# Mixture of experts on TensorE: sixteen leading chunks, one spread of the routing weights for eleven chunks, the norm in the same block

**Profiler page.** The page is one execution under the profiler, slowest core; times in us unless marked ns, Lnnn a source line. Parts: engine busy times, 40 slices in busy tenths (PEclk is TensorE's granted clock), DMA queues, the critical chain, the costliest instruction groups (busy, mean ns, idle before and its releaser), DMA issues. The chain is left out here.

```text
span 222.1 us, 3765 instructions; the slowest of 8 cores (217.3 to 222.1 us)
## 1 busy us (share of the span) xinstructions
PE 190.3 (86%) x1300; PEld 150.0 (68%) x1300; DVE 108.5 (49%) x360; ACT 94.6 (43%) x237; POOL 73.6 (33%) x109
## 2 busy tenths in 40 slices
PE   7998899999699997877669999999997799578950
PEld 3754578687487885746569999999974468555630
DVE  3511688789813244028945665566563143431430
ACT  4124212775713346258625555555403256503620
POOL 0002248679981111004925555555810000000000
PEclk9999955799955559699969999999999758766596
DMA  5999995000000000009991000000000000000000
GB/s 124 306 248 269 320 304 140 0 3 6 0 3 0 0 4 0 0 0 283 302 338 73 3 0 1 3 0 0 0 3 1 0 0 4 0 0 0 0 1 31
DMA packets 6231, 15.39 MB, mean 69 GB/s; under 512 B 2800, under 2 KB 4224, under 8 KB 5696
## 3 DMA queue, kind: packets, MB, share of 16 engines
q1 hardware_dynamic: 5776, 15.01, 22.7%
q10 hardware_dynamic: 432, 0.10, 0.3%
HBM read 14.98 MB, written 0.13 MB: 68 GB/s over the span
## 5 line engine op out<-in xcount | busy, mean ns | idle before, releaser
L2536 DVE TENSOR_TENSOR own_TP<-own_TP,own_rb_ps 128x264 f32<-128x264 f32 x44 | 18.9, 429 | 21.7 <-PE own_rb_ps L2562 21.7
L2441 ACT ACTIVATE own_SG<-own_g_ps 128x264 f32<-128x264 f32 x46 | 18.1, 392 | 23.8 <-PE own_g_ps L2375 23.8
L2452 POOL TENSOR_TENSOR own_eWL<-own_W_late,own_eWH 128x256 fp32r<-128x256 f32 x28 | 20.6, 737 | 15.7 <-ACT own_eWH L2432 15.7
L2373 PE MATMUL own_g_ps<-own_Hh,own_eWH 128*128 128x264 f32 x46 | 21.1, 460 | 2.1 <-ACT own_SG L2441 1.5
L2117 PEld LDWEIGHTS own_qk_bank<-own_wU,own_wqk 128*128 128x128 f32 x96 | 16.1, 250 | 6.6 <-issue 4.9
L2117 PE MATMUL own_qk_bank<-own_wU,own_wqk 128*128 128x128 f32 (+1 forms) x96 | 18.2, 338 | 1.4 <-DVE own_S L2192 0.9
L2569 PE MATMUL own_acc<-own_TP,own_W_late 128*128 128x264 f32 x56 | 17.6, 401 | 0.0
L2542 DVE TENSOR_TENSOR own_TP<-own_SG,own_u_ps 128x264 f32<-128x264 f32 x38 | 16.0, 422 | 1.9 <-PE own_u_ps L2375 1.9
L2310 ACT ACTIVATE own_PR<-own_s_bank,own_NM 128x80 f32<-128x80 f32 x48 | 11.7, 326 | 12.4 <-DVE own_NM L2207 12.4
L2238 POOL TENSOR_TENSOR own_S<-own_S,own_cs 128x256 f32<-128x256 f32 x16 | 13.6, 853 | 4.7 <-DVE own_S L2192 4.7
L2562 PE MATMUL own_rb_ps<-own_RT,own_esel 128*128 128x264 f32 x44 | 14.0, 319 | 0.0
(11 more groups left out here) (267 smaller groups left out, 426.5 us busy)
## 6 DMA issues: line engine op xcount, KB each, us to landing
own_W_late<-in_wm SPq DMA_DIRECT2D x1, 3840.0 KB, 20.3
own_eW<-in_wm SPq DMA_DIRECT2D x2, 768.0 KB, 7.1
own_eW<-in_wm SPq DMA_DIRECT2D x1, 1536.0 KB, 12.9
own_W_late<-in_wm SPq DMA_DIRECT2D x1, 1536.0 KB, 8.7
own_wqk<-in_wqk SPq DMA_DIRECT2D x1, 1024.0 KB, 7.2
own_wc<-in_cws SPq DMA_DIRECT2D x1, 768.0 KB, 12.8
own_wv<-in_wv SPq DMA_DIRECT2D x1, 512.0 KB, 9.2
own_wo<-in_wo SPq DMA_DIRECT2D x1, 512.0 KB, 9.8
```

The source lines that it names most:

```text
L2373: nc.tensor.matmul(out, high, moving_high, start=start, stop=False, skip_group_check=True)
L2441: nc.scalar.activation(SG[:, c % 2, :], g_ps[:, c % 2, :], ACT.Silu).then_inc(s_silu, 1)
L2452: nc.gpsimd.tensor_tensor(e.WL[:, c % SPLIT_SLOTS, :, :], loaded(c, slice(0, 2)), e.WH[:, c % SPLIT_SLOTS, :, :], ALU.subtract).then_inc(e ...
L2536: nc.vector.tensor_tensor(TP[:, k % RING, :], TP[:, k % RING, :], rb_ps[:, k % 2, :], ALU.mult).then_inc(s_hh, 1)
```

**Timings so far.**

| what | before |
| --- | --- |
| time, median of 3 runs (lowest to highest) | 226.17 us (225.99 to 226.33) |
| span of the profiled execution, slowest core | 222.1 us (8 cores: 217.3 to 222.1) |
| busy in the span: PE, PEld | 190.3 us (86%), 150.0 us (68%) |
| busy in the span: DVE, ACT, POOL | 108.5 us (49%), 94.6 us (43%), 73.6 us (33%) |
| mean granted TensorE clock of the slowest core | 0.839 |
| norm ahead of the experts, first to last instruction | 93.2 to 98.2 us |
| experts, first gate matmul to the sum into X | 99.4 to 169.0 us |
| VectorE's copy that makes `sel`, at the start (128x5632) | 3.09 us, at 3.88; VectorE's next operations start at 6.89 and 8.06 |

**Task.**

```python
def _L0_ffn_ref(hidden_states, gate_w, gate_bias, Wg, Wu, Wd, Sg, Su, Sd):
    H, I, E, TOP_K, NG, TOPK_GROUP, ROUTED_SCALE = 128, 88, 64, 8, 8, 4, 2.5
    def _route(x, gate_w, gate_bias):
        T = x.shape[0]
        scores = jax.nn.sigmoid(x @ gate_w.T)
        scores_for_choice = scores + gate_bias[None, :]
        grp = scores_for_choice.reshape(T, NG, E // NG)
        group_scores = jnp.sum(jax.lax.top_k(grp, 2)[0], axis=-1)
        _, gidx = jax.lax.top_k(group_scores, TOPK_GROUP)
        gmask = jnp.zeros((T, NG)).at[jnp.arange(T)[:, None], gidx].set(1.0)
        masked = jnp.where(jnp.repeat(gmask, E // NG, axis=1) > 0, scores_for_choice, 0.0)
        _, topk_idx = jax.lax.top_k(masked, TOP_K)
        topk_w = jnp.take_along_axis(scores, topk_idx, axis=1)
        topk_w = topk_w / (jnp.sum(topk_w, axis=-1, keepdims=True) + 1e-20) * ROUTED_SCALE
        return jnp.zeros((T, E)).at[jnp.arange(T)[:, None], topk_idx].add(topk_w)
    def _mlp(x, gw, uw, dw):
        return jax.nn.silu(x @ gw.T) * (x @ uw.T) @ dw.T
    rw = _route(x, gate_w, gate_bias)
    expert_out = jax.vmap(lambda gw_, uw_, dw_: _mlp(x, gw_, uw_, dw_))(Wg, Wu, Wd)
    return jnp.einsum('eth,te->th', expert_out, rw) + _mlp(x, Sg, Su, Sd)   # Sg: 176 rows

# x = L0_attn_seq (2, 1024, 128); sb, cb, gb: this layer's modulation
h = _layernorm(x) * (1 + ca) + sa
x = x + ga * _L0_attn_ref(h, ...)          # 16 heads of 64, segments of 64
h = _layernorm(x) * (1 + cb) + sb
x = x + gb * _L0_ffn_ref(h, ...)
# then a second layer: two Mamba2 scans (forward, backward), and a blockwise MLP
```

**Change tried.** The hidden units are laid out in another order. The experts are put into four teams of 16; a chunk of a team holds 8 rows of each of its 16 experts, so all eleven chunks of a team need the same spread of the routing weights. A spread is now three matmuls of 88 columns on an expanded copy of the weights (`RX`), made once for a team and kept in one of two PSUM banks. The expansion of the first team is VectorE's, that of the other three GpSimd's. The matrix `sel` goes away, with its copy at the start of the kernel and the load of `eye2`. Sixteen chunks instead of eight run ahead of the down products; 18 weight splits instead of 10 are made during the attention, spread over all of it, and the others two chunks ahead instead of four. The gate has three PSUM banks instead of two, the up product two as before, SG four buffers instead of two. Some waits between VectorE's routing steps are dropped or moved. The norm is written into the experts' block, with its last step on VectorE instead of ScalarE, and the sigmoid's table is loaded behind the root.

```diff
-            dve.wait_ge(s_eye, 16)
-            nc.vector.tensor_copy(e.sel[:, :].rearrange("p (e f) -> p e f", f=FF),
-                                  e.eye2[:, :].unsqueeze(2).broadcast_to([P, EXPERTS, FF]))
...
-            for c in range(SPLIT_EARLY):
+            for c in range(SPLIT_SLOTS):
                 pool.wait_ge(e.s_wh, c + 1)
                 nc.gpsimd.tensor_tensor(e.WL[:, c, :, :], e.W[:, c, 0:2, :], e.WH[:, c, :, :], ALU.subtract).then_inc(e.s_wl, 1)
...
-                if U >= 2 and split < SPLIT_EARLY:
+                while split < SPLIT_SLOTS * (U - 1) // (TS * UNITS - 2):
                     act.wait_ge(e.s_w[e.load_of[split]], 16)
                     nc.scalar.activation(e.WH[:, split, :, :], e.W[:, split, 0:2, :], ACT.Copy).then_inc(e.s_wh, 1)
                     split += 1
-            assert split == SPLIT_EARLY
+            assert split == SPLIT_SLOTS
...
-LEAD = 8
-SPLIT_AHEAD = 4
-SPLIT_EARLY = 10
-SPLIT_SLOTS = LEAD + 6
+LEAD = 16
+SPLIT_AHEAD = 2
+SPLIT_SLOTS = LEAD + SPLIT_AHEAD
 EARLY_LOADS, LATE_LOADS = (2, 4, 4, 8), (8, CHUNKS - 26)
+TEAM = 16
+TEAMS = EXPERTS // TEAM
+TEAM_CHUNKS = TEAM * FF // P
+PER_EXPERT = P // TEAM
+GATES, UPS = 3, 2
+SPREAD_AT = tuple(SHARED_CHUNKS + k * TEAM_CHUNKS + 4 for k in range(TEAMS - 1))
...
-    e.sel = sb("esel", [P, EXPERTS * FF], F32R)
...
-        lr_ps = ps("lr_ps", [P, BANK])
-        lg = lr_ps[0:WT, 0:WTILES * EXPERTS].rearrange("p (t e) -> p t e", t=WTILES)
-        rt = lr_ps[:, WTILES * EXPERTS:WTILES * EXPERTS + n]
-        g_ps, u_ps, rb_ps = (ps.banks(k, 2, n) for k in ("g_ps", "u_ps", "rb_ps"))
-        acc = ps("acc", [P, BANK])
-        s_lg, s_sig, s_v, s_route, s_tr, s_rt, s_g, s_u, s_uc, s_silu, s_t, s_rb, s_hh, s_down = (
-            sem("r_" + k) for k in ("lg", "sig", "v", "route", "tr", "rt", "g", "u", "uc", "silu", "t", "rb", "hh", "down"))
-        s_high, s_low = sem("r_high"), sem("r_low")
+        g_ps, u_ps, rb_ps = ps.banks("g_ps", GATES, n), ps.banks("u_ps", UPS, n), ps("rb_ps", [P, 2, BANK])
+        acc, small = ps("acc", [P, BANK]), rb_ps[:, 1, :]
+        lg = small[0:WT, 0:WTILES * EXPERTS].rearrange("p (t e) -> p t e", t=WTILES)
+        d_ps, r_ps, ms_ps = g_ps[:, 0, :], g_ps[:, 1, :], small[0:WT, n:n + WTILES]
...
+        def product_done(c):
+            return (s_early, c + 1) if c < LEAD else (s_late, c - LEAD + 1)
+
+        def team(c):
+            return (c - SHARED_CHUNKS) // TEAM_CHUNKS
+
+        def expand(engine, k):
+            wide = [WT, WTILES, TEAM, PER_EXPERT]
+            return engine.tensor_tensor(RX[:, k, :, :].rearrange("p t (e j) -> p t e j", j=PER_EXPERT),
+                                        SF[:, :, k * TEAM:(k + 1) * TEAM].unsqueeze(3).broadcast_to(wide),
+                                        WR[:, :].unsqueeze(2).unsqueeze(3).broadcast_to(wide), ALU.mult)
...
+            nc.scalar.preload_act_table(ACT.Sqrt)
+            act.wait_ge(s_d, 1)
+            nc.scalar.activation(SQ[:, :], d_ps, ACT.Square).then_inc(s_sq, 1)
+            act.wait_ge(s_ms, 1)
+            nc.scalar.activation(ST[:, :], ms_ps, ACT.Sqrt, bias=g.eps5[0:WT]).then_inc(s_root, 1)
+            nc.scalar.preload_act_table(ACT.Sigmoid)
+            act.wait_ge(s_h, 1)
             nc.scalar.activation(Hh[:, :], w.H[:, :], ACT.Copy).then_inc(s_high, 1)
-            nc.scalar.preload_act_table(ACT.Sigmoid)
             act.wait_ge(s_lg, 1)
             nc.scalar.activation(SC[:, :, :], lg, ACT.Sigmoid).then_inc(s_sig, 1)
             nc.scalar.preload_act_table(ACT.Silu)
 
             def round_weights(c):
                 act.wait_ge(e.s_w[e.load_of[c]], 16)
-                if c >= SPLIT_SLOTS:
-                    act.wait_ge(s_u, c - SPLIT_SLOTS + 1)
+                act.wait_ge(s_u, c - SPLIT_SLOTS + 1)
                 nc.scalar.activation(e.WH[:, c % SPLIT_SLOTS, :, :], loaded(c, slice(0, 2)), ACT.Copy).then_inc(e.s_wh, 1)
 
             for c in range(CHUNKS):
                 if c < LEAD:
                     act.wait_ge(s_u, c + 1)
-                    nc.scalar.activation(TP[:, c, :], u_ps[:, c % 2, :], ACT.Copy).then_inc(s_uc, 1)
+                    nc.scalar.activation(TP[:, c, :], u_ps[:, c % UPS, :], ACT.Copy).then_inc(s_uc, 1)
                 act.wait_ge(s_g, c + 1)
-                if c >= 2:
-                    act.wait_ge(s_t, c - 1)
-                nc.scalar.activation(SG[:, c % 2, :], g_ps[:, c % 2, :], ACT.Silu).then_inc(s_silu, 1)
-                if SPLIT_EARLY <= c + SPLIT_AHEAD < CHUNKS:
+                if c >= SGS:
+                    act.wait_ge(*product_done(c - SGS))
+                nc.scalar.activation(SG[:, c % SGS, :], g_ps[:, c % GATES, :], ACT.Silu).then_inc(s_silu, 1)
+                if SPLIT_SLOTS <= c + SPLIT_AHEAD < CHUNKS:
                     round_weights(c + SPLIT_AHEAD)
-                if c == LEAD:
-                    act.wait_ge(s_tr, 1)
-                    nc.scalar.activation(RT[:, :], rt, ACT.Copy).then_inc(s_rt, 1)
 
         @block.gpsimd
         def _(pool):
 
             for c in range(LEAD):
                 pool.wait_ge(s_silu, c + 1)
-                nc.gpsimd.tensor_tensor(TP[:, c, :], SG[:, c % 2, :], TP[:, c, :], ALU.mult).then_inc(s_t, 1)
-                if c + SPLIT_AHEAD >= SPLIT_EARLY:
-                    rest_of_weights(c + SPLIT_AHEAD)
-            for c in range(max(LEAD + SPLIT_AHEAD, SPLIT_EARLY), CHUNKS):
+                nc.gpsimd.tensor_tensor(TP[:, c, :], SG[:, c % SGS, :], TP[:, c, :], ALU.mult).then_inc(s_early, 1)
+            for c in range(SPLIT_SLOTS, CHUNKS):
                 rest_of_weights(c)
+                k = (c - SPLIT_SLOTS) // 2
+                if (c - SPLIT_SLOTS) % 2 == 0 and 1 <= k < TEAMS:
+                    pool.wait_ge(s_route, 1)
+                    expand(nc.gpsimd, k).then_inc(s_wide, 1)
...
+            dve.wait_ge(s_dc, 1)
+            dve.wait_ge(s_r, 1)
+            nc.vector.tensor_tensor(XN[:, :], D[:, :], r_ps, ALU.mult).then_inc(s_xn, 1)
+            dve.wait_ge(s_xn, 1)
+            nc.vector.tensor_scalar(w.H[:, :], XN[:, :], g.mod[:, 0, 4, 0:1], g.mod[:, 0, 3, 0:1], ALU.mult, ALU.add).then_inc(s_h, 1)
...
-            step(nc.vector.tensor_scalar(WS[:, :], WS[:, :], 1e-20, None, ALU.add))
+            step(nc.vector.tensor_scalar(WS[:, :], WS[:, :], 1e-20, 0.4, ALU.add, ALU.mult))
             step(nc.vector.reciprocal(WR[:, :], WS[:, :]))
-            step(nc.vector.tensor_scalar(WR[:, :], WR[:, :], 2.5, None, ALU.mult))
-            step(nc.vector.tensor_tensor(SF[:, :, :], SF[:, :, :], WR[:, :].unsqueeze(2).broadcast_to(shape), ALU.mult))
-            step(nc.vector.tensor_copy(RH[:, :, :], SF[:, :, :]))
-            nc.vector.tensor_copy(SP[:, :, 0, :], RH[:, :, :])
-            nc.vector.tensor_tensor(SP[:, :, 1, :], SF[:, :, :], RH[:, :, :], ALU.subtract).then_inc(s_route, 1)
-
-            dve.wait_ge(s_t, LEAD)
+            expand(nc.vector, 0).then_inc(s_route, 1)
+
             for c in range(LEAD, CHUNKS + LEAD):
                 k = c - LEAD
                 if SHARED_CHUNKS <= k:
-                    dve.wait_ge(s_rb, k - SHARED_CHUNKS + 1)
-                    dve.wait_ge(s_t, k + 1)
-                    nc.vector.tensor_tensor(TP[:, k % RING, :], TP[:, k % RING, :], rb_ps[:, k % 2, :], ALU.mult).then_inc(s_hh, 1)
+                    dve.wait_ge(s_spread, team(k) + 1)
+                    dve.wait_ge(*product_done(k))
+                    nc.vector.tensor_tensor(TP[:, k % RING, :], TP[:, k % RING, :], rb_ps[:, team(k) % 2, 0:n], ALU.mult).then_inc(s_hh, 1)
                 if c < CHUNKS:
                     dve.wait_ge(s_silu, c + 1)
                     dve.wait_ge(s_u, c + 1)
                     if c >= RING:
                         dve.wait_ge(s_down, c - RING + 1)
-                    nc.vector.tensor_tensor(TP[:, c % RING, :], SG[:, c % 2, :], u_ps[:, c % 2, :], ALU.mult).then_inc(s_t, 1)
+                    nc.vector.tensor_tensor(TP[:, c % RING, :], SG[:, c % SGS, :], u_ps[:, c % UPS, :], ALU.mult).then_inc(s_late, 1)
...
             def gate_up(c):
                 pe.wait_ge(e.s_wl, c + 1)
-                if c >= 2:
-                    pe.wait_ge(s_silu, c - 1)
-                three_parts(nc, g_ps[:, c % 2, :], *parts(c, 0), Hh[:, :], Hl[:, :], True, True).then_inc(s_g, 1)
-                if c >= 2:
-                    pe.wait_ge(*((s_uc, c - 1) if c - 2 < LEAD else (s_t, c - 1)))
-                three_parts(nc, u_ps[:, c % 2, :], *parts(c, 1), Hh[:, :], Hl[:, :], True, True).then_inc(s_u, 1)
-
-            def weights(c):
-                k = c - SHARED_CHUNKS
-                if k >= 2:
-                    pe.wait_ge(s_hh, k - 1)
-                nc.tensor.matmul(rb_ps[:, c % 2, :], e.sel[:, k * P:(k + 1) * P], RT[:, :], start=True, stop=True).then_inc(s_rb, 1)
+                if c >= GATES:
+                    pe.wait_ge(s_silu, c - GATES + 1)
```

(132 more changed lines are left out.)

10 lines of the change are left out of this document (4 added, 6 removed).

**Outcome.** Run time went down by 4.3%.

The changed kernel takes 215.40 us (median of 4 runs, 214.82 to 216.73) against 226.08 us before (224.93 to 226.33). The ratio is 0.957, with a 95% interval of 0.949 to 0.964: 4.3% faster, 9.8 us by the ratio (10.7 us between the medians). The forecast was 217.8 us, with a range of 214.3 to 221.5.

A forecast was written before the change was run, and what follows sets the result against it. TensorE was taken to set the experts' pace, except at their start and in the middle, where it waits for the routing. 12.1 us removed less 4.7 added gave 7.4, raised to 8.4: 217.8 us, range 214.3 to 221.5.

The forecast's parts named there:

- the tail: Experts' tail: down products no longer wait for a spread that waits for a product; VectorE's 429 ns sets the pace, about 1 us less.
- the buffers: Experts' first chunks: the idle time behind them shrinks with the third gate bank; net gain raised from 7.4 to 8.4 us.
- the net of the spreads: Experts on TensorE: 5.3 us of spreading matmuls removed, against 1.7 us for four new spreads; 3.6 us gained.
- the wait for the routing result: Middle of the experts: sixteen leading chunks cover TensorE's wait, saving 2.9 us of idle time and 1.7 us of clock.
- Its rival: Experts: most of the gain is the removed spreads with their chain through PSUM, the lead matters little; no chance given.
- The slots of the spreads: Experts on TensorE: 44 spreading matmuls at 0.12 us leave the path, 5.3 us saved.
- The four new spreads: Experts on TensorE: four spreads of three fp32 matmuls with 88 columns add an estimated 1.7 us.
- The lead at ScalarE's pace: Eight further leading chunks: ScalarE's two passes of about 392 ns against TensorE's 0.72 us cost 0.6 us.
- GpSimd's late remainders: Late chunks: GpSimd also makes three expansions and weights are rounded only two chunks ahead; an estimated 1.4 us of waits.
- The weight splits moved into the attention: Attention: eight more roundings and remainders move in, where VectorE and ScalarE have room; put at 1 us added.
- The block that went and the earlier tables: One block fewer and the earlier sigmoid table: an estimated 1.2 us saved.

**Why the prediction was right, and which of its terms were off.**

The forecast was 8.4 us faster (217.8 us); the kernel became 9.8 us faster by the ratio (226.1 to 215.4 us in the medians). The direction and the place were right: between the first gate product of the experts and the sum of their result into X the time fell from 70.2 to 58.9 us. That the total came so near owes something to luck. The terms for this stretch add up to 8.2 us, and it gained 11.3: the tail, the buffers and the routing were put too low or at nothing, the net of the spreads too high, and the sum held 1 us by judgement. On the slowest core of the profiled executions the stretch behind took 1.7 us more (54.8 against 53.1), which no term had.

**The main cause.** TensorE sets the pace of the experts, and its gaps and its time at the lower clock went, more than its work. A chunk's slots are 0.72 us for gate and up and 0.45 us for down; with the 44 spreading matmuls at 0.12 us, 46 chunks held 59.1 us before, which leaves 11.1 of 70.2 us for waits, for time at a low clock and for what little else TensorE does there. In the changed kernel they hold 53.8 us and four spreads of 0.59 us, together 56.2, which leaves 2.7 of 58.9 us. So 2.9 of the 11.3 us are work taken away, and 8.4 us are gaps closed. The gaps lay in three places: the wait for the routing result with the low clock behind it, the lead, and the tail, where each down product waited for a spread of its own. The kernel before with sixteen leading chunks and nothing else gained 3.7 us; from there to the changed kernel 4.0 us lie behind the last gate product, 2.8 us ahead of the 17th and 0.9 us between them. No one part carries most of the gain.

**The wait for the routing result** was put at 4.6 us (2.9 of idle time, 1.7 at a granted clock of 0.86 and 0.71). With eight leading chunks put back, the changed kernel's experts took 4.5 us more, with a wait of 3.3 us and a granted clock of 0.78; the kernel before with sixteen leading chunks and nothing else took 3.7 us less there and 221.5 us in all. This step was right in its place and near in size. It counted a little twice: the granted clock of 0.86 is that of the 4 us in which TensorE was busy for only 1.13, and whose idle time was in the sum already. Its rival, that the 44 spreads and their waits carry the gain, is true of a part as large: their slots and the tail, below.

**A term that was missing.** The sum had no gain from a shorter routing. The routing ended 13.4 us after the first gate product before and 10.8 us in the changed kernel: five steps of 2.25 us became one of 0.86, and the sigmoid began 0.15 us ahead of the first gate product (99.23 against 99.38) where it had begun 0.80 us behind it (100.19 against 99.39). With the lead, the buffers and a slot for every chunk all put back, the experts still took only 66.1 us against 70.2. Of these 4.1 us the tail is 2.2; up to the 17th gate product 3.2 us are gained, and 1.3 us are lost between. The shorter routing was not undone alone. It is the likely reason for the 3.2 us, but that isn't shown.

**The slots of the spreads** were put at 5.3 us. One matmul put back for each of the 44 chunks cost 4.7 us. The four new spreads were put at 1.7 us and take 2.4 (4 times 0.59). The net, 2.3 to 2.9 us, is less than the forecast 3.6.

**The lead at ScalarE's pace** was put at a loss of 0.6 us, from two passes of 392 ns against TensorE's 0.72 us (eight times 0.064 us is 0.5). It didn't occur: a leading chunk takes 0.73 us, TensorE's own slots. The passes overlap. Timeline of ScalarE in the changed kernel (start, duration):

```profile
101.43 0.40 ACT L2455 ACTIVATE own_TP<-own_u_ps 128x264 f32<-128x264 f32 x1
...
101.70 0.41 ACT L2459 ACTIVATE own_SG<-own_g_ps 128x264 f32<-128x264 f32 x1
...
101.99 0.41 ACT L2455 ACTIVATE own_TP<-own_u_ps 128x264 f32<-128x264 f32 x1
...
102.27 0.40 ACT L2459 ACTIVATE own_SG<-own_g_ps 128x264 f32<-128x264 f32 x1
```

They start every 0.28 us and last 0.40. The Trainium skill says in "ScalarE: Activation LUTs", under "What ACT_TABLE_LOAD costs", that back-to-back passes overlap by about 93 ns. This trace shows the overlap too, and here it is a little longer, about 0.12 us.

**The tail** was put at 1 us, with VectorE's 429 ns for a product as its pace. This was too little, by the same slip. VectorE does 16 products in 5.52 us, one each 0.35 us, and TensorE's down products, 16 in 7.39 us, set the pace at 0.46:

```profile
150.41 5.52 DVE L2569 TENSOR_TENSOR own_TP<-own_TP,own_rb_ps 128x264 f32<-128x264 f32 x16
150.89 7.39 PE L2608 MATMUL own_acc<-own_TP,own_W_late 128*128 128x264 f32 x32 [0.47 <-DVE own_TP L2569]
```

Before, each product of the tail waited 0.25 us for its own spread, and they followed each other every 0.68 us (core 5 of the kernel before):

```profile
166.44 0.43 DVE L2536 TENSOR_TENSOR own_TP<-own_TP,own_rb_ps 128x264 f32<-128x264 f32 x1 [0.25 <-PE own_rb_ps L2562]
167.12 0.43 DVE L2536 TENSOR_TENSOR own_TP<-own_TP,own_rb_ps 128x264 f32<-128x264 f32 x1 [0.25 <-PE own_rb_ps L2562]
```

From the last gate product to the sum into X the kernel before took 7.9 us and the changed kernel with eight leading chunks put back, which leaves as many down products there, 5.9: the tail was worth 2.0 us. With sixteen leading chunks on both sides it was 4.0 us (13.3 and 9.3).

**The buffers** had 1 us, added to the sum by judgement. Two gate banks and two SiLU buffers put back cost 3.0 us: in the lead TensorE then does 26 to 28 matmuls in 4 us instead of 35.

**GpSimd's late remainders** were put at 1.4 us of waits. All waits of TensorE's weight loads for them are 1.0 us, 0.5 us of TensorE's own. This was put a little high.

**The weight splits moved into the attention** were put at 1 us. The sum that begins the norm came at 91.9 us before and at 91.7 after, so they cost nothing that shows; whether the copy that went from the start hides a cost wasn't separated. The block that went and the earlier tables, put at 1.2 us, gave 0.4 us ahead of the first gate product and brought the first SiLU from 2.7 to 1.8 us behind it (102.11 less 99.39, 101.16 less 99.38).

**Given back behind the experts.** The forecast took the stretch from the sum into X to the end as unchanged. Its instructions are, but it went from 50.5 to 53.3 us in the median of the cores. It takes 48.6 to 53.1 us on the cores of one execution before, longer where the granted clock is low for longer: the two windows 12 to 20 us behind the sum into X, on core 0 (168.5) and core 5 (169.0) of the kernel before, read

```profile
180.50:184.50 4.00, 4.00 (x42) 3.56 (x40) 2.20 (x13) 3.94 (x8) 0.00 (x0) 1.00 0.02 6
184.50:188.50 4.00, 2.60 (x24) 1.98 (x20) 2.51 (x9) 3.92 (x9) 0.00 (x0) 1.00 0.00 0
```
```profile
181.00:185.00 4.00, 4.00 (x22) 3.26 (x24) 2.70 (x16) 3.68 (x7) 0.00 (x0) 0.55 0.02 6
185.00:189.00 4.00, 4.00 (x39) 3.30 (x35) 0.78 (x3) 2.21 (x7) 0.00 (x0) 1.00 0.00 0
```

Core 0 does 42 matmuls in the first of them, core 5 does 22 at half the clock, and their stretches are 48.8 and 53.1 us long. In the changed kernel all eight cores are at 0.50 from 12 to 14 us behind the sum, like core 5. That idle time of TensorE in the norm just ahead brings the fall was shown by seven more fill matmuls there: the stretch shrank to 48.2 us and the kernel to 209.3 us. How much the change itself gives back is less sure. Only one execution of each was traced, and of the four recorded runs of the changed kernel it is the one with the longest span on the median core, 209.6 us against 207.7 to 208.5. Over all recorded runs the median core went from 219.3 to 208.4 us, 10.9 us, where the stretches ahead of the sum into X gained 12.0 (11.3 in the experts), so about 1 us was given back. Why the fall lasts longer in the changed kernel than on five of the eight cores before, although that norm is the same, stays open.

The clock behind the experts also blurs the whole times of the kernels with parts put back. They moved by 2.7 us where the experts took 4.5 more (the shorter lead) and by 2.1 where they took 4.7 more (the added matmuls). The time is that of the slowest core, and in the changed kernel the slowest core stands 3.5 to 7.0 us above the median one, in these two 2.1 to 3.9. The median core, over four runs each, moved by 4.9 and 4.7 us, by 2.8 with two banks and two buffers and by 7.5 with all three parts put back, where the experts took 3.0 and 7.3 us more.

**What to carry to other kernels.**

Where one engine sets the pace, add up its slots, read from the starts of operations that follow each other and not from their durations; what the stage takes above that sum is gaps, and here they were three quarters of what was won. Parts of a change that fill the same wait can't be added: undone one by one they cost 12.2 us, together 7.3. And look at the granted clock behind the stage that was changed: seven idle-filling matmuls in a norm were worth 6 us of the slowest core's time, more than half of the whole change, and 2.8 us on the median core. Because that clock moves the slowest core by itself, the worth of a part is read from a stretch between two fixed instructions and from the median core of several runs.

**What of the hardware was not expected.**

The stretch behind the experts varies by 4.5 us between the cores of one execution, with the same instructions and another course of the granted clock. The Trainium skill describes in "TensorE: Matmul & The Clock Gate", Part 1, a gate that halves the clock after idleness and whose phase against the program varies from run to run; the traces agree in both, with 0.50 behind windows in which TensorE was busy for 2.6 and 2.8 of 4 us.

With the added fills, where the clock no longer fell in the norm, six of the eight cores showed a granted clock between the two levels, here core 6:

```profile
172.00:173.00 1.00, 1.00 (x10) 0.98 (x10) 0.16 (x1) 0.98 (x3) 0.00 (x0) 0.81 0.00 0
173.00:174.00 1.00, 0.28 (x4) 0.06 (x2) 0.90 (x4) 0.89 (x2) 0.00 (x0) 0.81 0.00 0
```

Cores 0 and 1 showed 1.00 there. The same part of the Trainium skill names a limit of 13/16 of the clock when at least three cores of a die run dense matmuls; the 0.81 agrees, and what set it here wasn't tried.
